# x staged in the gates' buffer by quarters, the first tile in halves, four rows of x to a partition

## The diff under test

Four things. (1) x is staged in `work`, the buffer of the gates, one quarter at a time, each quarter after the one before was split; both queues load it. (2) In the first tile every chunk of adj comes as two halves of 256 columns, each with its own semaphore, in the order x quarter, half, half; the weights are loaded on SyncE's queue behind the first half, and the preparation of the weights moves behind the first pieces. (3) A partition of the staged x holds four consecutive rows of x (2 KB), and so column 4c+b of adj belongs to lane c, block b: `turn` reads `raw` with a stride of four elements. (4) `rows` and `out` hold four consecutive rows to a partition; the TensorE transposes write `ps_h` and read `mixed` with a stride of four.

```diff
--- before.py
+++ after.py
@@ -50,6 +50,7 @@
     RING = 4
     HALVES = 2
     CHUNK_INC = 16 * QUADS
+    HALF = COLS // 2
     EPS = 1e-5
     VE_TILE = PIECES // 2
     LAG = 2
@@ -58,9 +59,12 @@
 
 
     adj_v = adj.rearrange("(t g c) (h j) -> h t c g j", t=TILES, g=GROUPS, h=QUADS)
-    x_v = x.rearrange("(h b c) d -> h c b d", h=QUADS, c=LANES)
-    rows_v = x.rearrange("(t h p) d -> t p h d", h=QUADS, t=TILES)
-    out_v = out.rearrange("(t h p) d -> t p h d", h=QUADS, t=TILES)
+    x_v = x.rearrange("(h s c b) d -> h c s (b d)", h=QUADS, c=LANES, b=PER)
+    rows_v = x.rearrange("(t p h) d -> t p h d", h=QUADS, t=TILES)
+    out_v = out.rearrange("(t p h) d -> t p h d", h=QUADS, t=TILES)
+
+    def x_blocks(q):
+        return slice(q * PIECES // QUARTERS, (q + 1) * PIECES // QUARTERS)
 
     def by_vector(s):
         return s % 2 == 1
@@ -88,8 +92,8 @@
         x_low = sb("x_low", [P, TILES, SPLIT * D], f32r)
         x_whole = sb("x_whole", [P, TILES, D])
         work = sb("work", [P, 4, ROWS])
-        x_stage = raw[:, RAW // 2:, :, :].rearrange("p s g c -> p (s g c)").rearrange("p (b d) -> p b d", d=D)
-        x_split = x_stage.rearrange("p (t b) d -> p t (b d)", b=PER)
+        x_stage = work[:, :, :].rearrange("p k r -> p (k r)").rearrange("p (s e) -> p s e", e=PER * D)
+        x_split = x_stage
 
         agg, mixed, half_hn, y_flat = (work[:, k, :] for k in range(4))
         tanh_z = half_hn
...
@@ -191,14 +196,22 @@
         @block.sync
         def _(sp):
             def load_x(q):
-                blocks = slice(q * BLOCKS // QUARTERS, (q + 1) * BLOCKS // QUARTERS)
-                for h in (0, 2, 1, 3):
-                    sp.dma_start(x_stage[LANES * h:LANES * (h + 1), blocks, :],
-                                 x_v[h, :, blocks, :]).then_inc(x_in[q], 16)
-
-            def await_split(q):
-                sp.wait_ge(x_high_done, 2 * q)
-                sp.wait_ge(x_low_done, q)
+                if q:
+                    sp.wait_ge(x_high_done, 2 * q)
+                    sp.wait_ge(x_low_done, q)
+                for h in SP_BANDS:
+                    sp.dma_start(x_stage[LANES * h:LANES * (h + 1), :, :],
+                                 x_v[h, :, x_blocks(q), :]).then_inc(x_in[q], 16)
+
+            def load_half(q, k):
+
+                slot = q % RAW
+                if q >= RAW:
+                    sp.wait_ge(piece_turned, PIECES_CHUNK * (q - RAW) + (k + 1) * PIECES_CHUNK // 2)
+                for h in SP_BANDS:
+                    sp.dma_start(raw[LANES * h:LANES * (h + 1), slot, :, k * HALF:(k + 1) * HALF],
+                                 adj_v[h, 0, :, :, q * COLS + k * HALF:q * COLS + (k + 1) * HALF]
+                                 ).then_inc(half_in[slot][k], 16)
 
             def load_chunk(t, q):
                 slot = q % RAW
@@ -226,14 +239,20 @@
                 sp.dma_start(out_v[u, :, h], y[:, h, :]).then_inc(stored, 16)
 
             load_x(0)
-            load_chunk(0, 0)
-            for q in range(1, QUARTERS):
+            load_half(0, 0)
+            sp.dma_start(w_rows[:, 0, :], w_msg).then_inc(w_in, 16)
+            sp.dma_start(w_rows[:, 1:4, :], w_ih.rearrange("(k e) d -> e k d", e=P)).then_inc(w_in, 16)
+            sp.dma_start(w_rows[:, 4:7, :], w_hh.rearrange("(k e) d -> e k d", e=P)).then_inc(w_in, 16)
+            sp.dma_start(bias_rows[0:1, :], b_msg.rearrange("(k e) -> k e", k=1)).then_inc(w_in, 16)
+            sp.dma_start(bias_rows[1:4, :], b_ih.rearrange("(k e) -> k e", e=P)).then_inc(w_in, 16)
+            sp.dma_start(bias_rows[4:7, :], b_hh.rearrange("(k e) -> k e", e=P)).then_inc(w_in, 16)
+            load_half(0, 1)
+            for q in range(1, CHUNKS):
                 load_x(q)
-            await_split(QUARTERS)
-            load_chunk(0, 1)
-            load_rows(0)
-            for q in range(RAW, CHUNKS):
-                next_chunk(0, q)
+                load_half(q, 0)
+                load_half(q, 1)
+                if q == 1:
+                    load_rows(0)
             for q in range(CHUNKS):
                 next_chunk(1, q)
                 if q == 0:
@@ -257,13 +276,15 @@
 
                 ve.wait_ge(x_high_done, 2 * q + 1)
                 ts = slice(q * TILES // QUARTERS, (q + 1) * TILES // QUARTERS)
-                nc.vector.tensor_tensor(x_low[:, ts, :], x_split[:, ts, 0:SPLIT * D], x_high[:, ts, :].bitcast(fp32),
+                nc.vector.tensor_tensor(x_low[:, ts, :], x_split[:, :, 0:SPLIT * D], x_high[:, ts, :].bitcast(fp32),
                                         ALU.subtract).then_inc(x_low_done, 1)
 
             def turn(t, s, first):
                 q, k = divmod(s, PIECES_CHUNK)
-                if k == 0:
-                    ve.wait_ge(raw_in[q % RAW], CHUNK_INC * (CHUNKS // RAW * t + q // RAW + 1))
+                if first and k % (PIECES_CHUNK // 2) == 0:
+                    ve.wait_ge(half_in[q % RAW][k // (PIECES_CHUNK // 2)], CHUNK_INC * (q // RAW + 1))
+                elif not first and k == 0:
+                    ve.wait_ge(raw_in[q % RAW], CHUNK_INC * (CHUNKS // RAW * (t - 1) + q // RAW + 1))
                 if first and s == RING - 1:
                     ve.wait_ge(w_turned, 1)
                 if not first or s >= RING:
@@ -272,7 +293,7 @@
                     ve.wait_ge(low_done, PIECES * t + s - RING + 1)
                     if by_vector(s - RING):
                         ve.wait_ge(ve_low_done, VE_TILE * t + ve_lows(s - RING + 1))
-                src = raw[:, q % RAW, :, k * PER * LANES:(k + 1) * PER * LANES]
+                src = raw[:, q % RAW, :, k * PER * LANES:(k + 1) * PER * LANES].rearrange("p g (c b) -> p g b c", b=PER)
                 dst = turned[:, s % RING, :, :].rearrange("p b (g c) -> p g b c", c=LANES)
                 nc.vector.transpose(dst, src).then_inc(piece_turned, 1)
 
@@ -342,25 +363,27 @@
             nc.vector.memset(zero[:, :], 0.0).then_inc(consts_done, 1)
             nc.vector.memset(eps[:, :], 4 * EPS).then_inc(consts_done, 1)
             nc.vector.memset(minus_half[:, :], -0.5).then_inc(consts_done, 1)
...
+            for s in range(PIECES):
+                if s % PIECES_CHUNK == 0:
+                    split_x(s // PIECES_CHUNK)
                 turn(0, s, True)
                 lows(0, s, True)
-                if s < QUARTERS - 1:
-                    split_x(s + 1)
+                if s == 2:
+                    prepare_weights()
                 early(0, s)
             with ve.Fori(1, TILES) as t:
                 for s in range(PIECES):
@@ -377,19 +400,39 @@
 
         @block.scalar
         def _(act):
...
+            def load_x(q):
+                if q:
+                    act.wait_ge(x_high_done, 2 * q)
+                    act.wait_ge(x_low_done, q)
+                for h in ACT_BANDS:
+                    act.dma_start(x_stage[LANES * h:LANES * (h + 1), :, :],
+                                  x_v[h, :, x_blocks(q), :]).then_inc(x_in[q], 16)
+
+            def load_half(q, k):
+
+                slot = q % RAW
+                if q >= RAW:
+                    act.wait_ge(piece_turned, PIECES_CHUNK * (q - RAW) + (k + 1) * PIECES_CHUNK // 2)
+                for h in ACT_BANDS:
+                    act.dma_start(raw[LANES * h:LANES * (h + 1), slot, :, k * HALF:(k + 1) * HALF],
+                                  adj_v[h, 0, :, :, q * COLS + k * HALF:q * COLS + (k + 1) * HALF]
+                                  ).then_inc(half_in[slot][k], 16)
 
             def split_x(q):
 
                 act.wait_ge(x_in[q], 16 * QUADS)
                 ts = slice(q * TILES // QUARTERS, (q + 1) * TILES // QUARTERS)
-                nc.scalar.activation(x_high[:, ts, :], x_split[:, ts, 0:SPLIT * D], ACT.Copy).then_inc(x_high_done, 1)
-                nc.scalar.activation(x_whole[:, ts, :], x_split[:, ts, SPLIT * D:], ACT.Copy).then_inc(x_high_done, 1)
+                nc.scalar.activation(x_high[:, ts, :], x_split[:, :, 0:SPLIT * D], ACT.Copy).then_inc(x_high_done, 1)
+                nc.scalar.activation(x_whole[:, ts, :], x_split[:, :, SPLIT * D:], ACT.Copy).then_inc(x_high_done, 1)
+
...
             def load_chunk(t, q):
                 slot = q % RAW
@@ -472,29 +515,41 @@
                         act.wait_ge(agg_done, t)
                     nc.scalar.activation(sum_a[:, :], ps_a[:, :], ACT.Copy).then_inc(a_copied, 1)
 
-            load_chunk(0, 0)
+            load_x(0)
+            load_half(0, 0)
             split_x(0)
-
...
-            for s in range(PIECES):
-                next_chunk(0, s, False)
+            load_half(0, 1)
+            load_x(1)
+            for s in range(PIECES):
                 round_high(0, s, True)
                 copy_a(0, s)
                 early(0, s)
+                if s == 1:
+                    prepare_weights()
+                    load_half(1, 0)
+                if s == 3:
+                    split_x(1)
+                    load_half(1, 1)
+                if s == 4:
```

(56 more changed lines are left out.)

## The computation

```python
# x [8192,128], adj [8192,8192], all fp32
agg = adj @ x
msg = relu(agg @ W_msg.T + b_msg)
gi, gh = msg @ W_ih.T + b_ih, x @ W_hh.T + b_hh   # 3 gates of 128
r = sigmoid(i_r + h_r); z = sigmoid(i_z + h_z)
n = tanh(i_n + r * h_n)
out = layernorm(x + (1 - z) * n + z * x)          # over the 128 columns
```

## Baseline

| | before |
|---|---|
| median of 3 runs | 925.38 us |
| profiled execution, its own time | 927.5 us |
| its span | 925.7 us |
| TensorE (PE) busy | 865.9 us, 94% |
| GpSimd (POOL) busy | 777.0 us, 84% |
| VectorE (DVE) busy | 753.4 us, 81% |
| ScalarE (ACT) busy | 563.2 us, 61% |
| DMA | 281.59 MB, mean 304 GB/s |
| mean granted TensorE clock | 0.979 |

### One profiled run, no edit

How to read it: one execution, slowest core, us unless ns; L and a number is a source line. 1 busy time by engine, 2 the same in 40 slices (tenths; PEclk the granted TensorE clock), 3 DMA queues, 4 the chain that set the end, 5 groups by cost and what they waited for, 6 DMA issues and landing times.

```text
span 925.7 us, 11834 instructions
## 1 busy us (share of the span) xinstructions
PE 865.9 (94%) x3272; PEld 608.9 (66%) x3272; DVE 753.4 (81%) x668; ACT 563.2 (61%) x589; POOL 777.0 (84%) x326
## 2 busy tenths in 40 slices
PE   0549999999999999999999999999999999999994
PEld 0326666677767777777777777777777767777772
DVE  1546878898978979888997979888998888899782
ACT  1424666666666666666766666667666666666662
POOL 0328889989998998989898998999899888989891
PEclk9859999999999999999999999999999999999997
DMA  9699999999999999999999999999999999999920
GB/s 269 114 284 313 334 304 307 331 342 350 295 318 347 314 342 314 338 303 330 323 350 344 318 302 323 330 317 350 348 306 349 276 348 311 335 323 329 340 76 22
DMA packets 161526, 281.59 MB, mean 304 GB/s; under 512 B 4967, under 2 KB 30446, under 8 KB 161518
## 3 DMA queue, kind: packets, MB, share of 16 engines
q1 hardware_dynamic: 92976, 146.81, 52.2%
q10 hardware_dynamic: 68542, 134.69, 45.1%
HBM read 277.29 MB, written 4.19 MB: 304 GB/s over the span
## 4 chain that ended last, share of the span: by engine, by line
PE 76%; DMA 13%; DVE 4%; ACT 2%; POOL 2%; issue 1%; SPq 1%; ACTq 0%; POOLq 0%; DVEq 0%
DMA raw<-in_adj 11%; PE ps_a L575 10%; PE ps_a L580 9%; PE ps_a L581 9%; PE ps_b L575 9%; PE ps_a L591 9%; PE ps_b L591 7%; PE ps_b L580 7%; PE ps_b L581 7%; DVE turned L277 2%; DMA raw<-in_x 2%; POOL low L528 2%; ACT high L418 1%; PE ps_m L630 1%; DVE x_low L260 1%
## 5 line engine op out<-in xcount | busy, mean ns | idle before, releaser
L528 POOL TENSOR_TENSOR low<-turned,high 128x1536 fp32r<-128x1536 f32 (+1 forms) x256 | 751.9, 2959 | 125.6 <-ACT high L418 69.7
L277 DVE STREAM_TRANSPOSE turned<-raw 128x2048 f32<-128x2048 f32 x256 | 580.0, 2290 | 127.3 <-DMA raw<-in_adj 112.8
L418 ACT ACTIVATE high<-turned 128x1536 fp32r<-128x1536 f32 x256 | 381.5, 1490 | 322.1 <-POOL low L528 153.1
L580 PE MATMUL ps_a<-high,x_low 128*128 128x512 f32 x384 | 203.8, 531 | 1.7 <-ACT high L418 1.6
L580 PE MATMUL ps_b<-high,x_low 128*128 128x512 f32 x384 | 201.5, 525 | 1.0 <-ACT high L418 1.0
L575 PE MATMUL ps_a<-turned,x_whole 128*128 128x512 f32 x256 | 134.8, 608 | 27.5 <-DVE turned L277 27.5
L581 PE MATMUL ps_a<-high,x_high 128*128 128x512 f32 x384 | 153.8, 401 | 0.0
L581 PE MATMUL ps_b<-high,x_high 128*128 128x512 f32 x384 | 151.1, 393 | 0.0
L575 PE MATMUL ps_b<-turned,x_whole 128*128 128x512 f32 x256 | 130.8, 592 | 1.3 <-DVE turned L277 1.3
L591 PE MATMUL ps_a<-low,x_high 128*128 128x512 f32 x384 | 110.2, 395 | 5.5 <-DVE low L284 5.5
L591 PE MATMUL ps_b<-low,x_high 128*128 128x512 f32 x384 | 109.1, 392 | 0.1
(11 more groups left out here) (93 smaller groups left out, 473.5 us busy)
## 6 DMA issues: line engine op xcount, KB each, us to landing
raw<-in_adj SPq DMA_DIRECT2D x128, 1024.0 KB, 12.7
raw<-in_adj ACTq DMA_DIRECT2D x128, 1024.0 KB, 13.6
raw<-in_x SPq DMA_DIRECT2D x16, 256.0 KB, 7.3
rows<-in_x SPq DMA_DIRECT2D x16, 256.0 KB, 11.5
out<-work SPq DMA_DIRECT2D x15, 256.0 KB, 10.5
out<-work SPq DMA_DIRECT2D x4, 64.0 KB, 1.6
turned<-in_L_gnn_W_ih ACTq DMA_DIRECT2D x1, 192.0 KB
turned<-in_L_gnn_W_hh ACTq DMA_DIRECT2D x1, 192.0 KB
```

The costliest lines, as they stand in the source:

```text
L277: nc.vector.transpose(dst, src).then_inc(piece_turned, 1)
L418: nc.scalar.activation(high[:, s % HALVES, :], turned[:, s % RING, 0:SPLIT, :].rearrange("p b r -> p (b r)"), ACT.Copy).then_inc(high_done, 1)
L528: nc.gpsimd.tensor_tensor(low[:, s % HALVES, 0:n], turned[:, s % RING, :, :].rearrange("p b r -> p (b r)")[:, 0:n], high[:, s % HALVES, 0: ...
L580: nc.tensor.matmul(ps[:, :], x_low[:, s, b * D:(b + 1) * D], rhs, start=False, stop=False)
```

## A guess before measuring

From 81.8 us on TensorE was taken to set the pace, with slack only in the stretch before. 925.4 us less 22 saved at the start plus 2 for TensorE's strides gave 905 us, range 892 to 924.

## On the chip

New time over old: 1.311, so slower.

The changed kernel takes 1212.41 us, the median of 4 runs (1210.75 to 1212.62), beside 925.68 us for the kernel before on the same chips. The ratio is 1.311, with a 95% interval of 1.308 to 1.314: 287 us slower, where the forecast was faster, and far outside its range.

The account below looks back on a forecast made before the run.

Parts of the forecast that it names:

- keep their element count; if their 2.3 us: VectorE's transposes of adj: the element count is unchanged, so if they stay at 2.3 us nothing is lost.
- The slower case: VectorE's sixteen strided transposes a tile 25% slower, VectorE at 55.7 us a tile, about 945 us; slower by over 0.5%: 0.15.
- The 22 us of the start: First tile's piece 13 (state_high) at 76 us, not 98.1: 69 for 19.6 MB, 4 to start, 3 for transpose and copy.
- set by TensorE, so the saving should reach the end: Later tiles cost 53.0 us each, set by TensorE, so the 22 us saved at the start should reach the end.
- The rate for 1 KB packets: First tile's half-chunk loads of adj: estimated 285 GB/s, from 220 with 512-byte and 345 with 2 KB packets.
- TensorE's strides: Eight TensorE transposes a tile at 272 ns, stride of four: a third slower would be some 11 us; 2 us counted.

## Looking back

### Why the prediction was wrong

The forecast was 905 us, faster; the kernel takes 1212.4 us, beside 925.7 before.

**The main cause.** Each VectorE transpose now reads its 2048 elements 16 bytes apart and takes 3.92 us instead of 2.29 us. Sixteen of them a tile add 26.0 us to VectorE's 46.5; 72.5 us is more than TensorE's 53.0, VectorE is busy for 459.17 of 460 us from 400 us on, and a tile there takes 71.8 us. Fifteen tiles that are 18.8 us longer are 282 of the 287 us. With this read put alone into the kernel before, it took 1215.5 us; with this read alone taken out of the changed kernel, it took 927.2 us.

**The step that failed** is the one that put the transposes at no cost: that they "keep their element count; if their 2.3 us" stays, nothing is lost. It left an operation at the duration of a contiguous read because its element count stayed, and no row had a strided read of VectorE to price it by. The slower case was named, with the right mechanism: strided transposes take VectorE past TensorE. But it was sized at 25% (945 us), where 71% was measured, and any slower outcome was given 0.15. VectorE had only 53.0 - 46.5 = 6.5 us of slack a tile, 0.4 us for each transpose or 18%, and that would have been the number to weigh: a doubt about the time of sixteen instructions a tile, against a slack of a fifth of them, should have had a wide range.

**The 22 us of the start** were mis-sized, and did not reach the end. Without the strided read, the new start brought the first tile's copy to state_high, at its piece 13, 14.5 us forward (83.6 us beside 98.1). The forecast added up bytes and put 3 us behind the last of them. In the run, VectorE last waited for adj until 65.8 us, and four transposes, the rounding of their pieces and the split of x's last quarter took 18 us more.

At the same piece of the second tile the lead was 3.6 us, and of the third it was gone (204.7 beside 204.6). The step that failed here is that a later tile is "set by TensorE, so the saving should reach the end". That is true of the steady state: TensorE was busy for 459.08 of 460 us. But between 80 and 205 us the DMA was as full as before, with a busy share of 1.02, and moved 293 GB/s where it had moved 324; TensorE sat idle for 10 us of these 125, 7 us more than before, and at a granted clock of 0.95. Most of it went before 120 us: VectorE waited 11.4 us for the second tile's first chunk, and from 80 to 120 us TensorE did 102 matmuls and not 145, some 11 us of its work. Part of the reason is seen: stretches in which only one half of the partitions was being loaded, at 205 GB/s instead of 360. The changed kernel itself shows the same: its second tile took 80.2 us and the later ones 71.8. With ScalarE's late loads issued earlier the third tile's lead was 3.6 us in the one profile taken, and the time 924.7 us beside 925.2, no difference that can be told; but that edit also held up ScalarE's own work. How much of the loss the one-sided loads make, and why the rest is lost, stays open.

**The rate for 1 KB packets**, 285 GB/s, was about right as an average (282 GB/s over the first 80 us) for a wrong reason. In the kernel without the strided read, from 70 to 76 us, 2001 of 2005 packets were under 2 KB and the rate was 331 GB/s, so 1 KB packets with both queues at work are not far below the 345 that the forecast read for 2 KB packets. Much of what pulled the average down were stretches with one queue at work, at 205 to 218 GB/s. The 220 GB/s that the forecast read as the rate of 512-byte packets came from such a stretch too: from 22 to 34 us of the kernel before, SyncE's queue was alone with x. It mixes the packets' size with the single queue.

**TensorE's strides** were counted at 2 us. The medians of the transposes moved by 1 and 12 ns of 272, eight a tile, 0.8 us over the kernel. The weight load ahead of the transposes that read with the stride went from 140 to 208 ns, but with only VectorE's strided read taken out the steady tile took 53.0 us as before. So the 2 us were enough, and nothing here hangs on them.

Beside the one run with the strided read alone (1215.5 us), the rest of the change is worth 3 us (1212.4), and beside the kernel before, with that read taken out, nothing that can be told (927.2 beside 924.4 us, the interval of the ratio from 0.9998 to 1.0038).

### What to carry to other kernels

Before a layout change puts a stride into the innermost read of an engine, work out that engine's slack per tile for each such instruction; where it is less than the instruction's own time, measure the strided instruction first, in a kernel that has several strides side by side. Here a stride of two was free and a stride of four cost 71%, so four rows of x to a partition made the wrong unit for the transposes. A lead won at the start is only kept if the transfers of the next tiles can run ahead too: look at bytes moved by the second and third tile, not only at when the first ends.

### What the runs showed of the hardware

**The price of a stride for VectorE's 32 x 32 transposes**, fp32 in SBUF, 2048 elements: 2.29 us at 4 bytes, 2.29 at 8, 2.97 at 12, 3.93 at 16, 3.80 at 64. It is flat up to two elements in 16 bytes, then climbs, and does not climb further at 64 bytes (there with the four blocks interleaved, one element apart, where the strides of two, three and four had them one behind the other). The Trainium skill, "SBUF — State Buffer", in the section "Door 1: The DMA port swizzle (why `[64,N]` ≈ `[32,N]`)", describes SBUF lines of 16 bytes that need at least two hits each for full bandwidth. By that rule, these runs agree. The same note goes on that four fp32 can be strided for free; here four fp32 cost 71%, and the measurement decides.

**One half of the partitions takes little more than 200 GB/s.** ScalarE's queue alone, loading partitions 64 to 127, moved 205 GB/s with its packets' time at 106% of the 16 engines; both queues, one on each half, 360 GB/s. With both queues crossed onto the same half, most slices lay between 202 and 235 GB/s; the steady average, faster slices included, fell from 327 to 235 GB/s and the kernel went from 925 to 1288 us, from an edit of two tuples. The same section of the Trainium skill's page "SBUF — State Buffer" gives each of 8 clusters two ports, one for partitions 0 to 63 and the other for 64 to 127, so that a transfer into one of these halves reaches 8 of the 16 ports. By that rule, the crossed bands agree.

**TensorE's transposes hardly feel a stride of 16 bytes.** Writing PSUM with it left 128 columns of fp32 at 273 ns; reading SBUF with it took 284 ns at the median, 272 before, and its weight load 208 ns, 140 before.
